# A two-layer adaptive FFN kernel: prologue in another order, and low halves moved between VectorE and GpSimd

### What is the reference?

```python
def _L0_cond_ref(x, embedding, ...):          # attention over 8 kernels, from a two-layer MLP
    att = softmax(h @ W2 + b2);  agg_w = einsum('bk,koi->boi', att, weight);  agg_b = att @ bias_k
    return einsum('boi,bih->boh', agg_w, x) + agg_b[:, :, None]
def _L0_ffn_ref(x, ...):                       # 4 active experts of rank 8, soft gate
    y = einsum('bth,oh->bto', x, W_base) + b_base
    z = einsum('bth,erh->bter', x, A);  contribs = einsum('bter,eor->bteo', z, Bm) * SCALING
    alpha = softmax(log(prior + EPS) + logits[..., active])
    return y + einsum('bteo,bte->bto', contribs, alpha)
def _L1_cond_ref(x, c, ...):                   # grouped convolution, 9 taps, plus a context term
    return conv(x, weight, groups=4) + (c @ c_weight.T)[:, :, None] + bias
def _L1_ffn_ref(x, ...):                       # 28 experts of rank 8, top 2 by logits
    return xf @ base_W.T + lora_out
x = x + _L0_ffn_ref(_L0_cond_ref(x, ...), ...)
x = x + _L1_ffn_ref(_L1_cond_ref(x, ...), ...)
```

### What was edited?

The loads come in another order: tile 0 of x and the first chunk of W0 ahead of the packed constants; the expert matrices in two loads (A, then B); the load of b1 (113 rows) after the store of x1 of tile 0, as one row and 112 rows. In the prologue TensorE computes u of tiles 0 and 1 in full and half of tile 2, with the small products between them, where before it computed u of tile 0 alone; tiles 2 and 3 are finished in step 0. The high halves of W0 are all on ACT, that of the first x on DVE, the zeroing of the mixing matrix is split between POOL and DVE, the copies of its blocks are spread otherwise, Gelu is run once on a constant ahead of its first use, and 12 instead of 7 matmuls on constants stand at the start. In the steps, the low half of c1 and that of the mixing matrix move from POOL to DVE (that of x stays on POOL), and ACT copies g0t before it waits for the exponential of the second layer's gate. Semaphores of u are separate for each half.

```diff
+            sp.dma_start(xt_sb[:, 0, :], xt[0]).then_inc(xt_loaded[0], 16)
+            load_w0(0)
             sp.dma_start(pack_sb[:], pack).then_inc(ld_pack, 16)
-            sp.dma_start(xt_sb[:, 0, :], xt[0]).then_inc(xt_loaded[0], 16)
-            for c in range(HC):
-                sp.dma_start(w_sb[:, c, :], w0[:, c * D:(c + 1) * D]).then_inc(ld_w0[c], 16)
+            for c in range(1, HC):
+                load_w0(c)
+            sp.dma_start(xt_sb[:, 1, :], xt[1]).then_inc(xt_loaded[1], 16)
+            load_experts(0, ld_a0)
             sp.dma_start(kw_sb[:], kw).then_inc(ld_kw, 16)
-            sp.dma_start(exp_sb[:], experts.rearrange("p (a d) -> p a d", a=2)).then_inc(ld_exp, 16)
-            sp.dma_start(xt_sb[:, 1, :], xt[1]).then_inc(xt_loaded[1], 16)
+            sp.dma_start(xt_sb[:, 2, :], xt[2]).then_inc(xt_loaded[2], 16)
+            load_experts(1, ld_b0)
             sp.dma_start(bb_sb[:], b_base).then_inc(ld_bb, 16)
-            sp.dma_start(xt_sb[:, 2, :], xt[2]).then_inc(xt_loaded[2], 16)
+            sp.dma_start(xt_sb[:, 3, :], xt[3]).then_inc(xt_loaded[3], 16)
...
-            sp.wait_ge(a0_mm, 1)
-            sp.wait_ge(b0_mm, 1)
-            sp.dma_start(b1_sb, b1.rearrange("p (a d) -> p a d", a=2)).then_inc(ld_b1, 16)
...
+                if at(s, 0):
+                    sp.wait_ge(a0_mm, 1)
+                    sp.wait_ge(b0_mm, 1)
+                    b1_v = b1.rearrange("p (a d) -> p a d", a=2)
+                    sp.dma_start(b1_sb[0:1], b1_v[0:1]).then_inc(ld_b1, 16)
+                    sp.dma_start(b1_sb[1:K1], b1_v[1:K1]).then_inc(ld_b1, 16)
...
-            xt_low(Tile(None, 0))
+            def xt_low(t):
+
+                after(pool, xt_hi_done, t)
+                pool.tensor_tensor(xt_lo[:, t.mod(2)], xt_sb[:, t.mod(4)], xt_hi[:, t.mod(2)].bitcast(f32),
+                                ALU.subtract).then_inc(xt_lo_done, 1)
+
+            for t in range(3):
+                xt_low(Tile(None, t))
             for c in range(HC):
                 pool.wait_ge(ld_w0[c], 16)
+            pool.wait_ge(mix_mm, 1)
             sum_chunks(w_sb, w_pair[:], w0_pairs_done, w0_sum, w0_sum_done)
-            xt_low(Tile(None, 1))
-            for n in range(UNROLL, NT, 7):
-                pool.memset(mix[:, n:n + 7, :], 0.0).then_inc(mix_zeroed, 1)
-            mix_low(Tile(None, 0))
-            xt_low(Tile(None, 2))
-            mix_low(Tile(None, 1))
+            xt_low(Tile(None, 3))
...
                     v = s + -LAG
-                    after(pool, c1_hi_done, v)
-                    pool.tensor_tensor(by_group(c1_lo[:, v.mod(2)]), by_phases(c1),
-                                       by_group(c1_hi[:, v.mod(2)].bitcast(f32)), ALU.subtract).then_inc(c1_lo_done, 1)
                     if at(v, 0):
                         pool.wait_ge(beta1_done, 1)
                     after(pool, g1_tr, v, -1)
                     pool.tensor_copy(g1[:, 1, 0:1], beta1[:, bass.ds(v.n(), 1)]).then_inc(g1_beta_done, 1)
-                if at(s, 0):
-                    xt_low(s + 3)
-                if (s + 2).live():
-                    mix_low(s + 2)
                 if (s + 4).live():
                     xt_low(s + 4)
...
             act.wait_ge(am_max_done, 1)
             nc.scalar.activation(am_exp[:], am[:], ACT.Exp, bias=am_max[:], accum_out=am_sum[:]).then_inc(am_exp_done, 1)
-            w0_high(3)
-            xt_high(Tile(None, 1))
             act.wait_ge(a0_mm, 1)
             nc.scalar.copy(w0_hi[:, :, 0:Z0N], p_act.rearrange("p (c n) -> p c n", c=HC)).then_inc(a0_hi_done, 1)
-            u_high(Tile(None, 0), "b")
+            u_high(second, "b")
+            u_high(first, "a")
+            xt_high(third)
             act.wait_ge(mix_zeroed, 1)
             act.wait_ge(mix_mm, 1)
             mix_copies(FIRST, range(BT // 2))
-            u_high(Tile(None, 0), "a")
-            mix_high(Tile(None, 0))
-            mix_high(Tile(None, 1))
-            xt_high(Tile(None, 2))
+            mix_high(first)
+            u_high(second, "a")
+            xt_high(fourth)
+            mix_high(second)
+            u_high(third, "b")
 
             def step(s):
                 if (s + -3).live():
...
+                if (s + 4).live():
+                    xt_high(s + 4)
+                if at(s, 0):
                     act.wait_ge(b0_mm, 1)
                     nc.scalar.copy(b0_round[:], p_b0).then_inc(b0_round_done, 1)
-                    xt_high(s + 3)
-                elif (s + 2).live():
-                    mix_high(s + 2)
-                if not at(s, 0) and (s + 4).live():
-                    xt_high(s + 4)
+                if (s + UA).live():
+                    u_high(s + UA, "b")
+                if s.live():
+                    after(act, g0_tr, s)
+                    nc.scalar.copy(g0t[:], p_g0t).then_inc(g0t_done, 1)
                 if (s + -LAG).live():
                     after(act, ntop_done, s, -LAG)
                     nc.scalar.activation(t_exp[:], top[:, 0:2], ACT.Exp, bias=ntop[:],
                                          accum_out=t_sum[:]).then_inc(t_exp_done, 1)
-                t = s + (1 if at(s, 0) else UA)
-                if t.live():
-                    u_high(t, "b")
-                if s.live():
-                    after(act, g0_tr, s)
-                    nc.scalar.copy(g0t[:], p_g0t).then_inc(g0t_done, 1)
-                if t.live():
-                    u_high(t, "a")
+                if (s + UA).live():
+                    u_high(s + UA, "a")
                 if at(s, 0):
-                    mix_high(s + 2)
-                    act.wait_ge(mix_zeroed, 5)
-                    for n, t in enumerate((s + 2, s + 3)):
-                        u_high(t, "b")
-                        u_high(t, "a")
-                        if n == 0:
-                            xt_high(s + 4)
-                        mix_copies(REST, [n])
+                    mix_copies(REST, [1])
...
+            u_low(first, "b")
+            dve.wait_ge(am_exp_done, 1)
+            V.reciprocal(am_rec[:], am_sum[:]).then_inc(am_rec_done, 1)
+            dve.wait_ge(am_rec_done, 1)
+            V.tensor_scalar(att[:], am_exp[:], am_rec[:], None, ALU.mult).then_inc(att_done, 1)
...
+                if (s + -LAG).live():
+
+                    v = s + -LAG
+                    after(dve, c1_hi_done, v)
+                    V.tensor_tensor(by_group(c1_lo[:, v.mod(2)]), by_phases(c1),
+                                    by_group(c1_hi[:, v.mod(2)].bitcast(f32)), ALU.subtract).then_inc(c1_lo_done, 1)
+                if s.live():
...
+                if at(s, 1):
+                    z_rows(REST, 2)
+                if (s + 2).live():
+                    mix_low(s + 2)
...
-            for _ in range(7):
+            for _ in range(12):
...
+            first, second, third = (Tile(None, t) for t in range(3))
+            banks, cols = HALVES["b"]
+
+            def first_chunk(c):
+
+                pe.wait_ge(w0_lo_done, c + 1)
+                hi_passes(p_u[:, banks], u_operands(first, cols)[c:c + 1], c == 0)
+
+            after(pe, xt_hi_done, first)
+            first_chunk(0)
             pe.wait_ge(m1_done, 1)
             mm(p_mlp, pack_sb[:, C_W1:C_W1 + P], m1[:], start=True, stop=True).then_inc(u2_mm, 1)
+            first_chunk(1)
             pe.wait_ge(m2_done, 1)
             mm(p_am, m2[:], pack_sb[:, C_W2:C_W2 + MK], start=True, stop=True).then_inc(am_mm, 1)
...
+            u_half(second, "b")
+            pe.wait_ge(ident_done, 1)
+            pe.wait_ge(att_done, 1)
+            nc.tensor.transpose(p_att, att[:], ident[:]).then_inc(att_t_mm, 1)
+            pe.wait_ge(a0_lo_done, 1)
+            u_half(first, "a")
 
...
-            pe.wait_ge(a0_lo_done, 1)
-            u_half(first, "a")
+            u_half(second, "a")
             pe.wait_ge(vmat_done, 1)
             mm(p_vrow, vmat[:], sel_r[:], start=True, stop=True)
             pe.wait_ge(a0_sum_done, 1)
             mm(p_rs0, ones[:], a0_sum[:], start=True, stop=True).then_inc(zrow_mm, 1)
             pe.wait_ge(beta1_done, 1)
+            pe.wait_ge(ld_b0, 16)
             mm(p_b0, sel[:], exp_sb[:, 1, :], start=True, stop=False)
-            pe.wait_ge(w0_sum_done, 1)
-            pe.wait_ge(picks_done, 2)
-            mm(p_b0, pick_rs0[:], w0_sum[:], start=False, stop=False)
+            u_half(third, "b")
 
...
+                    u_half(s + 2, "a")
+                    pe.wait_ge(w0_sum_done, 1)
+                    pe.wait_ge(picks_done, 2)
+                    mm(p_b0, pick_rs0[:], w0_sum[:], start=False, stop=False)
...
-                    ahead = (s + 1, s + 2, s + 3) if at(s, 0) else (s + UA,)
-                    running = ahead[0].live()
+                    running = (s + UA).live()
                     if running:
-                        for n, t in enumerate(ahead):
-                            u_half(t, "b")
-                            if n == 0:
```

(143 more changed lines are left out.)

19 lines of the change are left out of this document (5 added, 14 removed).

### What did one profiled run look like?

How to read it: one execution, slowest core, us unless ns; L and a number is a source line. 1 busy time by engine, 2 the same in 40 slices (tenths; PEclk the granted TensorE clock), 3 DMA queues, 4 the chain that set the end, 5 groups by cost and what they waited for, 6 DMA issues and landing times.

```text
span 424.1 us, 9587 instructions
## 1 busy us (share of the span) xinstructions
PE 396.4 (93%) x3187; PEld 337.6 (80%) x3187; DVE 297.1 (70%) x893; ACT 123.4 (29%) x384; POOL 124.1 (29%) x187
## 2 busy tenths in 40 slices
PE   6798549999999999999999999999999999999976
PEld 5677437888888888888888888888888888887764
DVE  5643866677777777877777777777787777767744
ACT  6123533333332223333222333222333332212210
POOL 4721373322222233333332322223333333111120
PEclk8559967999999999999999999999999999999999
DMA  7601165555556665666655555556656665565541
GB/s 249 252 2 54 59 156 125 151 138 152 159 149 155 170 173 153 168 173 173 173 143 151 151 154 152 154 162 173 166 156 173 173 173 149 122 159 145 141 111 49
DMA packets 70711, 63.04 MB, mean 149 GB/s; under 512 B 3899, under 2 KB 53275, under 8 KB 70565
## 3 DMA queue, kind: packets, MB, share of 16 engines
q1 hardware_dynamic: 70516, 62.77, 54.0%
q10 hardware_dynamic: 176, 0.04, 0.0%
HBM read 45.89 MB, written 16.91 MB: 148 GB/s over the span
## 4 chain that ended last, share of the span: by engine, by line
PE 79%; DVE 6%; DMA 6%; issue 4%; SPq 2%; ACT 2%; POOL 0%; POOLq 0%; ACTq 0%; DVEq 0%
PE p_y L836 12%; PE p_y L842 11%; PE p_y L837 11%; PE p_cvh L973 8%; PE p_u L842 6%; PE p_u L836 6%; PE p_u L837 6%; DMA x_scratch<-x 3%; PE p_cvh L842 3%; PE p_cvh L836 3%; PE p_cvh L837 3%; PE p_t L986 3%; PE p_y L959 2%; DVE y_sb L710 2%; DMA win<-x_scratch 1%
## 5 line engine op out<-in xcount | busy, mean ns | idle before, releaser
L456 POOL TENSOR_TENSOR c_lo<-c,c_hi 128x512 fp32r<-128x512 f32 x32 | 41.4, 1294 | 222.9 <-ACT c_hi L548 222.9
L836 PE MATMUL p_u<-w_hi,xt_hi 128*128 128x256 f32 (+1 forms) x256 | 72.4, 309 | 3.7 <-DVE w_lo L629 3.3
L837 PE MATMUL p_u<-w_lo,xt_hi 128*128 128x256 f32 (+1 forms) x256 | 68.8, 295 | 0.0
L728 DVE STREAM_TRANSPOSE c<-p_cvh 128x512 f32<-128x512 f32 x32 | 23.0, 717 | 55.5 <-PE p_cvh L973 55.5
L836 PEld LDWEIGHTS p_u<-w_hi,xt_hi 128*128 128x128 f32 x256 | 49.6, 194 | 5.7 <-issue 3.0
L543 ACT CAST g1t_hi<-p_t 113x256 fp32r<-113x256 f32 x32 | 12.0, 374 | 133.1 <-PE p_t L986 133.1
L836 PE MATMUL p_y<-w_hi,c_hi 128*128 128x512 f32 x124 | 49.5, 399 | 1.2 <-ACT exp_sb L590 0.7
L837 PEld LDWEIGHTS p_u<-w_lo,xt_hi 128*128 128x128 f32 x256 | 50.0, 195 | 0.0
L837 PE MATMUL p_y<-w_lo,c_hi 128*128 128x512 f32 x124 | 49.0, 396 | 0.0
L421 POOL TENSOR_TENSOR xt_lo<-xt_sb,xt_hi 128x512 fp32r<-128x512 f32 x32 | 41.5, 1296 | 17.6 <-ACT xt_hi L488 17.6
L842 PE MATMUL p_u<-w_hi,xt_lo 128*128 128x256 f32 (+1 forms) x256 | 44.4, 297 | 0.0
(11 more groups left out here) (180 smaller groups left out, 833.6 us busy)
## 6 DMA issues: line engine op xcount, KB each, us to landing
win<-x_scratch SPq DMA_DIRECT2D x96, 256.0 KB, 4.0
x_scratch<-x SPq DMA_DIRECT2D x32, 260.0 KB, 2.1
xt_sb<-in_xt SPq DMA_DIRECT2D x32, 256.0 KB, 4.7
x_sb<-in_x SPq DMA_DIRECT2D x32, 256.0 KB, 4.6
out<-y_sb SPq DMA_DIRECT2D x32, 256.0 KB, 2.6
w_sb<-in_w SPq DMA_DIRECT2D x4, 256.0 KB, 5.5
w_sb<-in_w SPq DMA_DIRECT2D x1, 1024.0 KB, 4.7
exp_sb<-in_experts SPq DMA_DIRECT2D x1, 512.0 KB, 6.9
```

The lines of the kernel that those rows point to most:

```text
L456: pool.tensor_tensor(by_group(c1_lo[:, v.mod(2)]), by_phases(c1), by_group(c1_hi[:, v.mod(2)].bitcast(f32)), ALU.subtract).then_inc(c1_lo_ ...
L728: V.transpose(c1[:], p_cv).then_inc(c1_tr, 1)
L836: mm(psum, lhs_hi, rhs_hi, start=start and n == 0, stop=False)
L837: mm(psum, lhs_hi, rhs_lo, start=False, stop=False)
```

### How fast was the old version?

| what | value |
|---|---|
| time, median of 3 (lowest to highest) | 427.09 us (424.11 to 427.12) |
| the profiled execution: own time, span | 425.94 us, 424.1 us |
| busy, share of the span | PE 93%, DVE 70%, ACT 29%, POOL 29% |
| 100 to 200 us, of 100 us | PE 99.63, DVE 73.85, ACT 28.99, POOL 29.77 |
| 0 to 75 us, PE busy by stretch (0-12, 12-20, 20-30, 30-40, 40-50, 50-60, 60-75) | 7.16, 5.94, 10.00, 8.80, 7.35, 4.35, 11.52 |
| mixing of tile 0, its low-rank part, convolution of tile 0 begin at | 30.82, 38.21, 62.76 us |
| median from issue to landing over the run: store to the scratch, windows | 2.1 us, 4.0 us |
| c_lo (second layer's low half) on POOL, xt_lo on POOL | 1294 ns, 1296 ns each |
| w_lo, 128x512 like c_lo, on DVE (chain of waits) | 0.69 us |

### Faster or slower?

Faster: a run takes 5.5% less time than it did.

The changed kernel takes 403.26 us (median of 4 runs, 402.26 to 405.24) against 427.11 us for the kernel before (424.11 to 429.17) on the same chip: a ratio of 0.9453, 95% interval 0.9386 to 0.952. The profiled executions took 425.94 and 405.24 us, spans 424.1 and 403.4, so the pair of traces shows 20.7 of the 23.85 us; the profiled one of after is the slowest of its four.

The account below looks back on a forecast made before the run. Before about 75 us waits and TensorE's clock were taken to bound the kernel, after that TensorE; 427 less 15 (prologue) less 6 (g0t wait) gave 406 us, 8 times in 10 between 398 and 416.

Parts of the forecast that it names:

- 15 in the prologue: Prologue, all its terms together: the change saves 12 to 18 us, say 15.
- 6 in the steps: Steady steps: TensorE's wait for g0t, 7.1 us in 25 tiles, goes almost wholly, about 6 us.
- the round trip: Prologue, tile 0's x1 through the scratch: b1 behind the store, convolution some 10 us after the low-rank part, against 24.6.
- moved products: Prologue, TensorE: u of tiles 1 to 3 moves ahead of the low-rank part, which starts later by about 5 us.
- a denser start: Start, clock 0.50 from 12 to 30 us: dense products and earlier W0 halves win back 3 to 6 us.
- the early copy of g0t: Steps, ACT: g0t copied ahead of the gate's exponential is ready before TensorE needs it, about 6 us.
- a load on DVE: Steps: DVE gains c1's low half, 0.69 us, but has room, since it waits 1.8 us a tile for the convolution.
- The way to a slower kernel: Steps: longer DVE chain delays g0s or c1_lo, TensorE waits 1 us a tile, 32 us, ending near 438; slower 0.02.

### Why was the prediction right, and where its reasons were not?

- **The outcome.** Forecast 406 us (398 to 416) as 427 less 15 in the prologue and 6 in the steps; measured 403.26 against 427.11 before. The traces show 12.7 us up to the third tile's c1 (DVE's transpose of the second layer's convolution), 7.8 in the 24 tiles from there, 0.2 at the end. The other 3 us are spread between executions: the traced one of before was 1.2 us below its median, that of after 2.0 above. The prologue's own terms (14.6 off the round trip, 5 for moved products, 3 to 6 won by a denser start) give 12.6 to 15.6 us, not the 12 to 18 that was written; the measured 12.7 lies at their lower end.
- **Main cause.** The first convolution's result was held by two chains of nearly equal length, and the change cuts both. One is the load of b1, 113 rows: it ran at about 26 GB/s (45 to 55 us), and tile 0's store and windows stood behind it (14.8 us from store to windows). The prediction read 82 GB/s for it, but that stretch holds the windows too. The other is DVE's order: from tile 0's residual to tile 1's gate DVE took 10.65 us (39.55 to 50.20) with u of tiles 2 and 3, eight copies and the gate rows, and tile 1's gate leads by way of tile 4's u to the splits of the second layer's weights, ahead of the first c1. Before the change DVE was idle for 0.93 us ahead of that c1. Splitting the load alone gave 426.26 us, no gain (ratio 0.9997, 0.996 to 1.0033); the changed kernel with the load whole behind the store took 420.03, and its third tile came no earlier than before.
- **The step that failed** is the price of the largest loss, the round trip of tile 0's x1 through the scratch, taken by itself. The mechanism was right: with b1 split the store lands in 2.1 us, and after the change the convolution follows the low-rank part by 11.6 us (39.26 to 50.89; some 10 foretold). But the wait was counted as the load's alone, without asking what ended next; by itself it was worth nothing that can be measured. The reorder, booked only as a denser start, was needed to cash it by what it did to DVE. DVE's stretch from tile 0's residual to tile 1's gate shrank by 8.25 us (10.65 to 2.40). Putting the copies and gate rows back into it alone made it 3.8 us longer (409.05 us). The rest is u of tiles 2 and 3, which no longer stands there; its low halves and the waits for them fill 4.3 us of the stretch before the change, and this part was not run by itself.
- **The denser start** came out about as priced, with the clock against it in the traced run. TensorE is busy all of 12 to 20 us now, and yet the granted clock is still 0.50 there, the 1.2 GHz level. Tile 0's low-rank part begins at 39.26 us against 38.21, but u of tiles 2 and 3, which took 6.2 us of TensorE behind it before (38.59 to 44.78), is done by then: some 5 us won, 3 to 6 foretold. The traced run is the latest of six that share the new order of TensorE's prologue; the others begin the low-rank part at 34.94 to 37.88 us. Not all of an earlier start lasts: of the four that also load b1 split and keep the new order of DVE, the residual of tile 0 begins at 35.8 to 40.1 us and the third tile's c1 at 74.95 to 77.47.
- **The steps.** Forecast 6 us from the early copy of g0t; measured 7.8, 0.32 us a tile. The wait that went is the named one, but the reason is not the copy alone. Putting the copy back behind the exponential left the period at 11.153 us, putting c1's low half back on POOL at 11.130, and only both together brought back 11.450 (412.31 us). So the move of c1's low half, which the prediction booked as a load on DVE, is a second remedy for the same wait: it brings the gate's exponential 0.34 us earlier, and a copy behind it is then still in time. That the named term came out has some luck in it, since either of two changes would have won it. About 0.24 us of the 0.32 is the wait (7.1 us over the 29 tiles of the stretch); the other 0.08 returned with it. It may be the first product behind the wait, which takes 0.38 us in the kernels that wait and 0.29 in the change; this was not tested, and the ends of matmuls are modelled in the profile.
- **The way to a slower kernel** that was named, a longer DVE chain at 1 us of TensorE a tile, did not come: DVE is 77.33 us busy of 100 instead of 73.85, and still waits 1.8 us a tile for the convolution.

### What carries over to other kernels?

Before a wait is priced, look at what else ends near it: the idle time of the other engine ahead of the same step (0.93 us here) is a first estimate of what cutting this wait alone can return. It is not a firm bound, for the other engine's work can move too: here the split alone moved GpSimd's work beside the gate of tile 1, which then took 5.3 us instead of 2.2. Two changes of which one wins nothing by itself may win much together, and two that each seem needed may do the same job; undoing one at a time shows neither case fully, so undo both as well. If a load crawls, look at its row count (112 rows and one here, in place of 113), and keep it out of the way of a round trip that something waits for.

### What did the runs show of the hardware?

- A load of 452 KB in 113 rows moved at about 26 GB/s (the kernel before, 45 to 55 us), while the same data as 112 rows and one went by among loads that together reached 379 GB/s. A store of 260 KB issued behind the 113 rows took 14.8 us to land, and 2.1 us with the load split. The Trainium skill, "DMA: Bandwidth & Descriptors", section "Why a DMA increments its semaphore by 16 and not by 1", has the number of engines as the largest number up to 16 that divides the slowest dimension on both sides; 113 is prime and would get one, 112 would get 16. The rates here agree.
- Some small DVE operations end only when a POOL operation beside them ends: alpha on 128x4 took 0.62 us beside c_lo on POOL (the two end at 207.51 and 207.48 us), 0.77 in one tile with c1's low half put back, and 0.23 without; the rounding of g0s took 1.20 us beside xt_lo, and 0.19 where it began ahead of xt_lo (44.73 against 44.79 us). Not all do: the reciprocal just ahead of alpha took 0.17 us beside the same c_lo. The Trainium skill, "SBUF — State Buffer", section "SBUF: two separate sides", calls the port pair that the two engines share an exclusive lock, held for a whole instruction, against VectorE operations of certain kinds; the stalled ones here agree.
- The column of the granted clock can miss a spell. In the run with b1 split alone it reads 1.00 from 10 to 30 us, where a 292-column matmul takes 0.45 us, as in the kernel before at 0.50, and 0.30 us at full clock. There the durations decide.
